# Where TensorE multiplies two groups of exponentials with V: behind the next unit's scores, or straight behind the output projection and the transposes

## The chip, the cores and the metric

The kernel runs on one core of a Trainium2 chip. The metric is the time of one execution on the device, in microseconds (us); lower is better.

## The reference: what is computed

One layer of cross attention with layer norm, in float32: 8 batches, 112 queries and 375 keys each, width 256, 16 heads of 16 columns.

```python
Q = (query @ Wq.T + bq)       # split into 16 heads of 16
K = (key_value @ Wk.T + bk)
V = (key_value @ Wv.T + bv)
scores = einsum('bhqd,bhkd->bhqk', Q, K) / sqrt(16)
attn = softmax(scores, axis=-1)
context = einsum('bhqk,bhkd->bhqd', attn, V)
x = context @ W_o.T + b_o + query
out = (x - mean(x)) / sqrt(var(x) + 1e-5) * ln_gamma + ln_beta
```

## The kernel before, in words

**Units.** The work of batch i is cut into 12 units (u = 0 to 11). A unit is a group of four heads (u // 3) and a third of the keys (u % 3, 125 keys). Units are counted through as n = 12 i + u. In each unit TensorE makes the shifted scores of the unit, four heads by 112 queries, transposed, into one of two PSUM banks `st_bank` (`shifted_scores`, L973, two matmuls); ScalarE takes their exponentials into one of nine places of `p_tile`, which lies in the tile `pw` (L628). Three units make a group. When its three exponentials are there, `values(b, g)` (L991) multiplies them with V: 12 products, four heads by three thirds of the keys, in a quarter of `pv_bank`'s columns, a head to every 32 rows. V has 16 columns a head and one of ones for the softmax's denominator, so a product loads only 17 columns of weights.

**The maxima.** The shift of the scores is the row maximum of a head. TensorE makes plain scores of one head (`scores_for_max`, L940, one matmul) into one of three banks `mx_bank`; VectorE reduces them (L743). A batch's 16 heads are done one to two batches ahead of its units: `MAX_HEADS` gives each unit one or two heads, the first right behind the unit's shifted scores, the second at the unit's end. `scores_for_max(n)` waits until the maximum of head n - 3 has been read. When all of a batch are there, `transpose_max` (L955) turns them, VectorE splits them in a high and a low part (L748, L750, `take_shift`), and two DMAs on SyncE's queue (L359) put them into `q_stack` as two more rows of the scores' operand. Unit 0 of the batch waits for these DMAs.

**Everything else sits between the units at fixed places**, and each engine runs its own list in order:

- u = 0, from batch 3 on: the output projection of batch i - 3 (`out_project`, L1022); batch 2 has there the bias of V (`bias_of_values`, L1064). VectorE does the layer norm (L776, L778, L780: sum, statistics, their aggregate) in unit 1, between that unit's first and second maximum.
- u = 2, 3, 4: the projection of V for batch i + 2 (`v_project`, L885), taken by ScalarE (L559).
- u = 6, batches 1 to 5: the transposes of the finished products of batch i - 1 (`transpose_o`, L1002), from batch 2 on ahead of them `transpose_max` with the transposes of the normalised rows (`norm_columns`, L1010) in the same PSUM bank. Batch 0 has `transpose_max` at u = 8, batch 1 at u = 7. From batch 2 on ScalarE copies the normalised rows out of that bank (L619) behind the exponential of unit 7.
- u = 8 and 10, batches 1 to 4 (9 and 11 in batch 0): the projection of K for batch i + 3 (`k_project`, L885). It writes the bank in which the transposes before it lie, and so first waits for their readers: `claim` looks up the last job of the bank in `JOBS` and its reader in `last_read`, for `transpose_max` that copy of ScalarE (`o_normT_ready`), or in the first batches VectorE's split (`shift_ready`).

**The products.** Up to unit 74 they come in pairs of groups, at u = 1 (groups 2 and 3 of the batch before) and at u = 7 (groups 0 and 1 of this batch), 24 products each time. `shifted_scores(n)` waits for the exponential of unit n - 2, `values` for that of its last unit. ScalarE copies `pv_bank` out (L603, `take_o`) behind the exponential of unit 1.

Of the kernel before, what the change touches and what calls it, by code (L numbers as in the profile page):

```python
# [32 lines left out]
NC = 3  # L33
# [3 lines left out]
NG = H // 4  # L37
# [20 lines left out]
HALF = UNITS // 2  # L58
# [44 lines left out]
def build(nc, x_nat, xT, ctxT, wT, woT, b_cols, bv_cols, b_o, gamma, beta, out):  # L103
    ctx = ExitStack()
    with ctx:
# [93 lines left out]
        SINGLE = UNITS * (B - 2) + NC  # L199
# [3 lines left out]
        def pv_of(b, g):  # L203
            return pv_bank if b < B - 1 or g != NG // 2 else mx_bank[2]
# [663 lines left out]
        def _(pe):  # L868
            def claim(*job):

                m, n = m_job(*job)
                if n >= 1:
                    kind, *at = JOBS[m][n - 1]
                    done, count = last_read[kind](*at)
                    pe.wait_ge(done, count)
                return m_bank[m], m_full[m]
# [81 lines left out]
            def shifted_scores(i, u):  # L958
                n, g, c = UNITS * i + u, u // NC, u % NC
                qk = q_stack_of(i)  # L960
                if i == 0 and u % HALF == 0:
                    pe.wait_ge(half_in[u // HALF], 32)
                if i >= 1 and u == 0:
                    pe.wait_ge(shift_in[i % 2], 32 * ((i + 1) // 2))
                if n < WIDE + 2:
                    if n >= 2:
                        pe.wait_ge(exp_done, n - 1)
                elif n < WIDE + len(wide_ring):
                    pe.wait_ge(max_read, B * H)
                else:  # L970
                    pe.wait_ge(exp_done, n - len(wide_ring) + 1)
                for k in range(2):
                    last = nc.tensor.matmul(st_of(n)[0:KC, k * 2 * Q:(k + 1) * 2 * Q],  # L973
                                            k_stack[i % 3][:, 2 * g + k, c * KC:(c + 1) * KC],
                                            q_stack[qk][:, :, q_pair(2 * g + k), i - Q_STACKS[qk][0], :], start=True, stop=True)
                last.then_inc(st_full, 1)

            def values(b, g, chunks=range(NC)):

                pe.wait_ge(exp_done, UNITS * b + NC * g + chunks[-1] + 1)  # L980
                if g == 0 and chunks[0] == 0:
                    pe.wait_ge(v_ready, 2 * b + 2)
                    if b >= 1:
                        pe.wait_ge(o_raw_ready, b)
                if b == B - 1 and g == NG // 2:
                    pe.wait_ge(pv_clear, 2)
                if b == B - 1 and g == NG - 1:
                    pe.wait_ge(last_taken[0], 1)
                for c in chunks:
                    for j in range(4):  # L990
                        last = nc.tensor.matmul(pv_of(b, g)[32 * j:32 * j + VW, g * Q:(g + 1) * Q],  # L991
                                                v_sb[b % VR][0:KC, c, 4 * g + j, :],
                                                p_tile[0:KC, (UNITS * b + NC * g + c) % PR, j, :],
                                                start=(c == 0), stop=(c == NC - 1))
                if chunks[-1] == NC - 1:
                    last.then_inc(pv_done, 1)
# [17 lines left out]
            def transpose_o_norm(b):  # L1014
                dst, full = claim("ONT", b)
                norm_columns(dst, b).then_inc(full, 1)
# [9 lines left out]
            def transpose_last(k):  # L1026

                dst, full = claim("OT_LAST", k)
                pe.wait_ge(last_taken[k], 1)
                if k == 1:  # L1030
                    pe.wait_ge(exp_done, UNITS * B - 2)
                for g in range(LAST[k].start, LAST[k].stop):
                    at = (g - LAST[k].start) * PART
                    last = nc.tensor.transpose(dst[0:Q, at:at + PART], o_raw[(B - 1) % 2][:, g * Q:(g + 1) * Q],
                                               ident[:, :])
                last.then_inc(full, 1)
# [55 lines left out]
            for i in range(B):  # L1092
                for u in range(UNITS):
                    n = UNITS * i + u
                    heads = MAX_HEADS[n]
                    shifted_scores(i, u)
                    for h in heads[:1]:
                        scores_for_max(h)
                    if i == B - 1 and u in (5, 8, 11):
                        values(i, u // NC - 1)  # L1100
                    elif n >= SINGLE and u % NC == 1 + (n > LATE) and not (i == B - 1 and u > 2):
                        values(*divmod(n // NC - 1, NG))
                    elif n < SINGLE and u % HALF == 1 and n > 2:
                        for group in (n // NC - 2, n // NC - 1):
                            values(*divmod(group, NG))
                    if i == 0:
                        for kind, *at in FIRST_JOBS.get(u, ()):
                            projects[kind](*at)
                    if u == U_BIAS and i == 2:
                        bias_of_values()  # L1110
                    if u == U_OUT and i >= 3:
                        out_project(i - 3 if i < B - 1 else B - 3)
                    if u == 2 and i == 6:
                        transpose_o_norm(4)
                    if u == 3 and i == 6:
                        transpose_o(5)
                    if u == 5 and i == 6:
                        out_project(4)
                    if i + 1 < B and u == U_MT[i]:
                        transpose_max(i + 1)  # L1120
                    if u == U_OT and 1 <= i <= 5:
                        transpose_o(i - 1)
                    if u == 4 and i == B - 1:
                        transpose_o(B - 2)
                    if u == 6 and i == B - 1:
                        transpose_o_norm(B - 2)
                    if u == 8 and i == B - 1:
                        out_project(B - 2)
                    if u == UNITS - 1 and i == B - 1:
                        transpose_last(0)  # L1130
                    if i + V_AHEAD < B and u in U_V:
                        v_project(i + V_AHEAD, U_V.index(u))
                    if i + AHEAD < B and u in U_K[min(i, 1)]:
                        k_project(i + AHEAD, U_K[min(i, 1)].index(u))
                    if u == U_Q and i in (1, 2):
                        q_project(3, i - 1)
                    for h in heads[1:]:
                        scores_for_max(h)
# [44 lines left out]
```

## Time and profile before

| what | value |
|---|---|
| runs, median | 143.36 us (142.3 and 144.42) |
| the profiled execution | 144.47 us |
| its span, first to last instruction | 142.6 us |
| TensorE busy (matmuls) | 130.6 us, 92% of the span |
| VectorE busy | 97.2 us, 68% |
| ScalarE busy | 88.3 us, 62% |
| GpSimd busy | 82.3 us, 58% |

The span is what the trace covers; the 1.87 us beyond it lie around the instructions. A row of a timeline gives the start, the time until the last matmul's modelled end, engine, line, operation, the tiles written and read, and, in brackets, how long the engine sat idle before and what ended it. Matmuls overlap, so what one takes of TensorE is best read as the distance from its start to the next one's. A float32 product is recorded as two passes, so 24 products are 48 records.

### The profile page before, as it was taken

The page shows a single profiled execution, that of the slowest core. Times are in us where ns is not written, and L with a number is a line of the kernel's source. Part 1 is how long each engine was busy: PE and PEld are TensorE (multiplying, and loading weights), DVE is VectorE, ACT ScalarE, POOL GpSimd, SP SyncE. Part 2 cuts the span into 40 slices and gives each one's busy share as a digit, 9 for nine tenths or more (in the row PEclk, how much of TensorE's full clock was granted, in tenths as well). Part 3 has the DMA queues.
Part 4 walks back from the last instruction along what each step waited for, and adds up shares of the span by engine and source line. Part 5 has one row for each costly group of instructions (what it writes and reads, how often), then busy time and mean ns, then how long its engine had stood idle before and what let it go on. Part 6 is the DMA issues. An engine that isn't in the chain of part 4 may idle for free.

```text
span 142.6 us, 3936 instructions
## 1 busy us (share of the span) xinstructions
PE 130.6 (92%) x1481; PEld 115.7 (81%) x1481; DVE 97.2 (68%) x226; ACT 88.3 (62%) x179; POOL 82.3 (58%) x105
## 2 busy tenths in 40 slices
PE   4999887499999999998999999999999999999960
PEld 4799766499788978997998989898989888878720
DVE  5986799397865785668559756876687787521532
ACT  3576545238667666758594859583958566788420
POOL 8348899980743672402269994870489106598351
PEclk9999999689999999999999999999999999999999
DMA  4997797690078962453217016641280000011111
GB/s 109 353 341 253 223 296 274 250 291 9 7 181 249 297 173 68 153 179 106 73 56 272 5 42 173 242 168 38 73 301 16 20 23 5 4 37 34 37 29 35
DMA packets 16067, 19.59 MB, mean 137 GB/s; under 512 B 2592, under 2 KB 15456, under 8 KB 16048
## 3 DMA queue, kind: packets, MB, share of 16 engines
q1 hardware_dynamic: 14944, 17.42, 37.8%
q0 software_dynamic: 640, 1.64, 4.5%
q10 hardware_dynamic: 464, 0.28, 0.6%
q8 instruction: 12, 0.20, 0.6%
q14 instruction: 7, 0.06, 0.1%
HBM read 6.30 MB, written 0.92 MB: 51 GB/s over the span
## 4 chain that ended last, share of the span: by engine, by line
PE 78%; SPq 9%; DMA 4%; DVE 3%; issue 2%; ACT 1%; POOLq 0%; DVEq 0%; ACTq 0%
PE m_bank L885 17%; PE st_bank L973 14%; PE mx_bank L940 14%; PE pv_bank L991 14%; SPq L327 6%; PE m_bank L1022 4%; PE mx_bank L1071 3%; DMA q_stack<-shift_half 3%; SPq L268 3%; PE m_bank L1002 2%; DMA q_stack<-shift 2%; PE mx_bank L973 2%; PE m_bank L913 1%; PE m_bank L1010 1%; PE m_bank L1054 1%
## 5 line engine op out<-in xcount | busy, mean ns | idle before, releaser
L743 DVE TENSOR_REDUCE mx<-mx_bank 112x1 f32<-112x375 f32 x128 | 63.8, 541 | 23.4 <-PE mx_bank L940 23.2
L628 ACT ACTIVATE pw<-st_bank 125x448 f32<-125x448 f32 x86 | 45.4, 545 | 22.0 <-PE st_bank L973 21.6
L940 PE MATMUL mx_bank<-k_stack,q_stack 128*112 128x376 f32 x128 | 43.7, 357 | 0.5 <-DVE mx L743 0.5
L973 PE MATMUL st_bank<-q_stack,k_stack 128*125 128x224 f32 x172 | 35.6, 289 | 3.0 <-DMA q_stack<-shift_half 2.6
L973 PEld LDWEIGHTS st_bank<-q_stack,k_stack 128*125 128x125 f32 x172 | 29.4, 191 | 6.1 <-issue 4.0
L940 PEld LDWEIGHTS mx_bank<-k_stack,q_stack 128*112 128x112 f32 x128 | 22.7, 182 | 3.1 <-issue 1.7
L431 POOL TENSOR_TENSOR k_hl<-k_full,k_hl 128x376 fp32r<-128x376 f32 x10 | 10.3, 1032 | 19.8 <-ACT k_hl L549 19.8
L991 PE MATMUL pv_bank<-pw,v_sb 125*17 125x112 f32 x744 | 21.7, 260 | 0.0
L991 PEld LDWEIGHTS pv_bank<-pw,v_sb 125*17 125x17 f32 x744 | 16.6, 97 | 3.2 <-issue 1.7
L405 POOL TENSOR_TENSOR c_hl<-c_raw,c_hl 128x752 fp32r<-128x752 f32 x6 | 11.0, 1840 | 12.7 <-ACT c_hl L520 12.7
L885 PE MATMUL m_bank<-w_hl,c_hl 128*125 128x256 f32 x126 | 18.2, 282 | 0.0
L885 PEld LDWEIGHTS m_bank<-w_hl,c_hl 128*125 128x125 f32 x126 | 17.2, 186 | 0.0
L885 PE MATMUL m_bank<-c_hl,w_hl 128*128 128x376 f32 x84 | 16.6, 335 | 0.3 <-DVE shift L750 0.3
L885 PEld LDWEIGHTS m_bank<-c_hl,w_hl 128*128 128x128 f32 x84 | 14.5, 188 | 0.5 <-DVE shift L750 0.5
L462 POOL TENSOR_SCALAR yo<-z,mv,rstd 112x256 f32<-112x256 f32 x7 | 8.7, 1237 | 0.8
L451 POOL TENSOR_SCALAR var_eps<-mv 112x1 f32<-112x1 f32 x7 | 1.6, 234 | 12.3 <-DVE mv L780 12.3
L559 ACT COPY v_sb<-m_bank 125x512 f32<-125x512 f32 (+1 forms) x14 | 6.8, 482 | 2.4 <-PE m_bank L885 1.9
L545 ACT ACTIVATE k_full<-m_bank,bqk 128x376 f32<-128x376 f32 x10 | 5.8, 575 | 3.8 <-PE m_bank L885 3.8
L520 ACT CAST c_hl<-c_raw 128x752 fp32r<-128x752 f32 x8 | 6.5, 812 | 1.7 <-DMA c_raw<-ctxT 1.7
L1022 PE MATMUL m_bank<-wo,o_normT 128*112 128x256 f32 x28 | 7.4, 388 | 0.0
L603 ACT COPY o_raw<-pv_bank 128x448 f32<-128x448 f32 x7 | 3.7, 533 | 5.5 <-PE pv_bank L991 5.5
L776 DVE TENSOR_TENSOR z<-m_bank,x_space 112x256 f32<-112x256 f32 x7 | 2.9, 416 | 5.0 <-PE m_bank L1022 5.0
(115 smaller groups left out, 176.7 us busy)
## 6 DMA issues: line engine op xcount, KB each, us to landing
k_stack<-k_hl SPq DMA_DIRECT2D x48, 188.0 KB, 2.5
c_raw<-ctxT SPq DMA_DIRECT2D x8, 375.0 KB, 4.1
q_stack<-q_hl SPq DMA_DIRECT2D x9, 112.0 KB, 2.3
x_space<-x_nat SPq DMA_DIRECT2D x4, 224.0 KB, 3.1
out<-yo SPq DMA_DIRECT2D x8, 112.0 KB, 2.0
pw<-wT SPq DMA_DIRECT2D x2, 256.0 KB, 4.7
q_stack<-q_hl POOLq DMA_DIRECT2D x3, 168.0 KB, 2.8
q_stack<-q_hl SPq DMA_DIRECT2D x3, 168.0 KB, 2.9
```

Of the source, the lines that this page charges most:

```text
L327: sp.dma_start(k_stack[b % 3][slot:last + 1:SPREAD, HP * t:HP * (t + 1), :].rearrange("r a n -> r (a n)") .bitcast(F32), k_hl[b % 2][:, pa ...
L405: nc.gpsimd.tensor_tensor(c_hl[b % 2][:, 1, :, :], c_raw[b % 2][:, :, :], c_hl[b % 2][:, 0, :, :].bitcast(F32), op=ALU.subtract).then_inc( ...
L431: nc.gpsimd.tensor_tensor(k_hl[b % 2][:, 1, t, :], k_full[:, t, :], k_hl[b % 2][:, 0, t, :].bitcast(F32), op=ALU.subtract).then_inc(k_lo, 1)
L462: nc.gpsimd.tensor_scalar(yo[b % 2][:, :], z[b % 2][:, :], mv[b % 2][:, 0:1], rstd[:, 0:1], op0=ALU.subtract, op1=ALU.mult).then_inc(y_rea ...
L559: nc.scalar.copy(v_sb[b % VR][0:KC, c0:c0 + chunks, :, 0:DK], src[0:KC, 0:chunks * D].rearrange("p (c h d) -> p c h d", c=chunks, h=H)).th ...
L628: nc.scalar.activation(p_tile[0:KC, n % PR, :, :], st_of(n)[0:KC, 0:4 * Q].rearrange("p (j q) -> p j q", j=4), ACT.Exp, scale=float(DK) ** ...
L743: nc.vector.tensor_reduce(mx[b % 2][:, h % 2, q_pair(h // 2):q_pair(h // 2) + 1], mx_bank[n % MR][0:Q, 0:KV], axis=AX_X, op=ALU.max, negat ...
L885: last = nc.tensor.matmul(dst, lhs(a, e), rhs(c, e), start=(k + e == 0), stop=(k == len(PRODUCTS) - 1 and e == EC - 1))
L940: nc.tensor.matmul(mx_bank[n % MR][0:Q, 0:KVP], q_stack[k][:, side, q_pair(h // 2), b - Q_STACKS[k][0], :], k_stack[b % 3][:, h // 2, :], ...
L973: last = nc.tensor.matmul(st_of(n)[0:KC, k * 2 * Q:(k + 1) * 2 * Q], k_stack[i % 3][:, 2 * g + k, c * KC:(c + 1) * KC], q_stack[qk][:, :, ...
L991: last = nc.tensor.matmul(pv_of(b, g)[32 * j:32 * j + VW, g * Q:(g + 1) * Q], v_sb[b % VR][0:KC, c, 4 * g + j, :], p_tile[0:KC, (UNITS * b ...
L1022: last = nc.tensor.matmul(dst[0:Q, D:2 * D], o_normT[b % 2][:, k, :], wo[:, k, :], start=(k == 0), stop=(k == EC - 1))
```

## The change

The pair of groups moves by nearly one unit: from u = 1 and u = 7, behind that unit's shifted scores and first head, to u = 0 and u = 6, behind the output projection (or the bias) and behind the transposes, ahead of the unit's second head. The condition starts at n > 0; the pair of groups that is multiplied and all products stay the same, and so do the lists of the other engines.

```diff
-                    elif n < SINGLE and u % HALF == 1 and n > 2:
-                        for group in (n // NC - 2, n // NC - 1):
-                            values(*divmod(group, NG))
                     if i == 0:
                         for kind, *at in FIRST_JOBS.get(u, ()):
                             projects[kind](*at)
...
                     if u == UNITS - 1 and i == B - 1:
                         transpose_last(0)
+                    if 0 < n < SINGLE and u % HALF == 0:
+                        for group in (n // NC - 2, n // NC - 1):
+                            values(*divmod(group, NG))
                     if i + V_AHEAD < B and u in U_V:
                         v_project(i + V_AHEAD, U_V.index(u))
```

Twelve places move (n = 6, 12, ..., 72, before n = 7, 13, ..., 73). Three of them, on TensorE. In the rows L973 are a unit's shifted scores, L940 a head's scores for the maximum, L991 the products, L885 a projection.

From the output projection in unit 0 of batch 4 to the head of unit 3, before:

```order
L1022 MATMUL m_bank<-wo,o_normT 112x256 x2
L940 MATMUL mx_bank<-k_stack,q_stack 112x376
L973 MATMUL st_bank<-q_stack,k_stack 125x224 x2
L940 MATMUL mx_bank<-k_stack,q_stack 112x376
L991 MATMUL pv_bank<-pw,v_sb 17x112 x24
L940 MATMUL mx_bank<-k_stack,q_stack 112x376
L973 MATMUL st_bank<-q_stack,k_stack 125x224 x2
L940 MATMUL mx_bank<-k_stack,q_stack 112x376
L885 MATMUL m_bank<-w_hl,c_hl 125x256 x6
L940 MATMUL mx_bank<-k_stack,q_stack 112x376
L973 MATMUL st_bank<-q_stack,k_stack 125x224 x2
L940 MATMUL mx_bank<-k_stack,q_stack 112x376
```

The products stand behind two heads and unit 1's scores. In the changed kernel the same piece reads:

```order
L1022 MATMUL m_bank<-wo,o_normT 112x256 x2
L991 MATMUL pv_bank<-pw,v_sb 17x112 x24
L940 MATMUL mx_bank<-k_stack,q_stack 112x376
L973 MATMUL st_bank<-q_stack,k_stack 125x224 x2
L940 MATMUL mx_bank<-k_stack,q_stack 112x376 x2
L973 MATMUL st_bank<-q_stack,k_stack 125x224 x2
L940 MATMUL mx_bank<-k_stack,q_stack 112x376
L885 MATMUL m_bank<-w_hl,c_hl 125x256 x6
L940 MATMUL mx_bank<-k_stack,q_stack 112x376
L973 MATMUL st_bank<-q_stack,k_stack 125x224 x2
L940 MATMUL mx_bank<-k_stack,q_stack 112x376
```

The products moved to straight behind the projection, ahead of two heads and unit 1's scores that stood before them; two heads now stand side by side, and the projection of V keeps its place.

From the transposes in unit 6 of batch 3 to the projection of K in unit 8, before:

```order
L1010 MATMUL m_bank<-ident,o_norm 128x112 x2
L955 MATMUL m_bank<-ident,mx 16x112
L1002 MATMUL m_bank<-ident,o_raw 112x128 x4
L973 MATMUL st_bank<-q_stack,k_stack 125x224 x2
L940 MATMUL mx_bank<-k_stack,q_stack 112x376
L991 MATMUL pv_bank<-pw,v_sb 17x112 x24
L973 MATMUL st_bank<-q_stack,k_stack 125x224 x2
L940 MATMUL mx_bank<-k_stack,q_stack 112x376
L885 MATMUL m_bank<-c_hl,w_hl 128x376 x6
```

The products stand behind unit 7's scores and head. The same piece in the changed kernel:

```order
L1010 MATMUL m_bank<-ident,o_norm 128x112 x2
L955 MATMUL m_bank<-ident,mx 16x112
L1002 MATMUL m_bank<-ident,o_raw 112x128 x4
L991 MATMUL pv_bank<-pw,v_sb 17x112 x24
L973 MATMUL st_bank<-q_stack,k_stack 125x224 x2
L940 MATMUL mx_bank<-k_stack,q_stack 112x376
L973 MATMUL st_bank<-q_stack,k_stack 125x224 x2
L940 MATMUL mx_bank<-k_stack,q_stack 112x376
L885 MATMUL m_bank<-c_hl,w_hl 128x376 x6
```

Unit 7's scores and its head stand behind the products instead of ahead of them; the projection of K keeps its place.

From the second projection of Q in unit 6 of batch 0 to the transpose of the maxima in unit 8, before:

```order
L885 MATMUL m_bank<-q_stack,w_hl 128x336 x6
L940 MATMUL mx_bank<-k_stack,q_stack 112x376
L973 MATMUL st_bank<-q_stack,k_stack 125x224 x2
L940 MATMUL mx_bank<-k_stack,q_stack 112x376
L991 MATMUL pv_bank<-pw,v_sb 17x112 x24
L940 MATMUL mx_bank<-k_stack,q_stack 112x376
L973 MATMUL st_bank<-q_stack,k_stack 125x224 x2
L940 MATMUL mx_bank<-k_stack,q_stack 112x376
L955 MATMUL m_bank<-ident,mx 16x112
```

Two heads, with unit 8's scores, stand between the products and the transpose. In the changed kernel:

```order
L885 MATMUL m_bank<-q_stack,w_hl 128x336 x6
L991 MATMUL pv_bank<-pw,v_sb 17x112 x24
L940 MATMUL mx_bank<-k_stack,q_stack 112x376
L973 MATMUL st_bank<-q_stack,k_stack 125x224 x2
L940 MATMUL mx_bank<-k_stack,q_stack 112x376 x2
L973 MATMUL st_bank<-q_stack,k_stack 125x224 x2
L940 MATMUL mx_bank<-k_stack,q_stack 112x376
L955 MATMUL m_bank<-ident,mx 16x112
```

The products moved ahead of two heads and unit 7's scores, so four heads now lie between them and the transpose of the maxima.

## Rows read from the trace of the kernel before

**Rows 1.** Timeline of TensorE's weight loads, batch 3, unit 7 (brackets: idle before)

```profile
82.43 1.09 PEld L991 LDWEIGHTS pv_bank<-pw,v_sb 125*17 125x17 f32 x48 [0.19 <-issue]
```

**Rows 2.** Timeline of TensorE's matmuls, batch 4, units 0 to 3

```profile
88.79 0.53 PE L940 MATMUL mx_bank<-k_stack,q_stack 128*112 128x376 f32 x1
...
89.36 0.34 PE L940 MATMUL mx_bank<-k_stack,q_stack 128*112 128x376 f32 x1
89.63 1.34 PE L991 MATMUL pv_bank<-pw,v_sb 125*17 125x112 f32 x48
90.91 0.42 PE L940 MATMUL mx_bank<-k_stack,q_stack 128*112 128x376 f32 x1
...
92.64 0.33 PE L940 MATMUL mx_bank<-k_stack,q_stack 128*112 128x376 f32 x1
92.81 0.40 PE L885 MATMUL m_bank<-w_hl,c_hl 128*125 128x256 f32 x2
```

**Rows 3.** Timeline of TensorE's matmuls, the last group of batch 7

```profile
134.76 0.32 PE L1034 MATMUL st_bank<-ident,o_raw 128*112 128x128 f32 x1
135.01 0.39 PE L991 MATMUL pv_bank<-pw,v_sb 125*17 125x112 f32 x8
```

**Rows 4.** Timeline of TensorE's matmuls, batch 3, units 6 to 8

```profile
81.52 0.60 PE L1002 MATMUL m_bank<-ident,o_raw 128*112 128x128 f32 x4
81.87 0.46 PE L973 MATMUL st_bank<-q_stack,k_stack 128*125 128x224 f32 x2
...
82.43 1.34 PE L991 MATMUL pv_bank<-pw,v_sb 125*17 125x112 f32 x48
83.71 0.48 PE L973 MATMUL st_bank<-q_stack,k_stack 128*125 128x224 f32 x2
...
84.20 1.19 PE L885 MATMUL m_bank<-c_hl,w_hl 128*128 128x376 f32 x6
```

**Rows 5.** Timeline of VectorE, batch 4, units 0 to 3

```profile
89.35 1.00 DVE L743 TENSOR_REDUCE mx<-mx_bank 112x1 f32<-112x375 f32 x2 [0.57 <-PE mx_bank L940]
90.27 0.42 DVE L776 TENSOR_TENSOR z<-m_bank,x_space 112x256 f32<-112x256 f32 x1
...
91.37 1.00 DVE L743 TENSOR_REDUCE mx<-mx_bank 112x1 f32<-112x375 f32 x2
```

**Rows 6.** Timeline of TensorE's matmuls, batch 0 from unit 6, unit 0 of batch 1

```profile
36.06 0.34 PE L940 MATMUL mx_bank<-k_stack,q_stack 128*112 128x376 f32 x1
...
37.98 0.42 PE L940 MATMUL mx_bank<-k_stack,q_stack 128*112 128x376 f32 x1
...
39.13 0.26 PE L955 MATMUL m_bank<-ident,mx 112*16 112x112 f32 x1 [0.34 <-DVE mx L743]
...
42.99 0.48 PE L973 MATMUL st_bank<-q_stack,k_stack 128*125 128x224 f32 x2 [0.37 <-DMA q_stack<-shift]
```

**Rows 7.** Timeline of VectorE, batch 0, units 7 and 8

```profile
37.35 0.56 DVE L700 SCALAR_TENSOR_TENSOR q_hl<-m_bank,bqk,q_hl 128x336 fp32r<-128x336 f32 x1
38.44 1.00 DVE L743 TENSOR_REDUCE mx<-mx_bank 112x1 f32<-112x375 f32 x2 [0.53 <-PE mx_bank L940]
39.42 0.26 DVE L748 CAST shift<-m_bank 16x112 fp32r<-16x112 f32 x1
```

**Rows 8.** Timeline of ScalarE, end of batch 3 and unit 0 of batch 4

```profile
88.41 0.97 ACT L628 ACTIVATE pw<-st_bank 125x448 f32<-125x448 f32 x2
```

**Rows 9.** Timeline of ScalarE, batch 3, units 7 and 8

```profile
82.81 0.34 ACT L619 COPY o_normT<-m_bank 128x224 f32<-128x224 f32 x1
84.23 0.55 ACT L628 ACTIVATE pw<-st_bank 125x448 f32<-125x448 f32 x1 [1.08 <-PE st_bank L973]
```

**Rows 10.** Timeline of TensorE's matmuls, batch 1, units 7 and 8

```profile
50.99 0.46 PE L973 MATMUL st_bank<-q_stack,k_stack 128*125 128x224 f32 x2
...
53.73 1.29 PE L885 MATMUL m_bank<-c_hl,w_hl 128*128 128x376 f32 x6 [0.26 <-DVE shift L750]
```

**Rows 11.** Busy time by stretch: length, busy us of each engine, granted clock, DMA

```profile
26.00:28.00 2.00, 1.23 (x5) 1.25 (x6) 0.15 (x1) 0.38 (x1) 2.00 (x2) 0.56 0.82 295
```

## The prediction, made before the changed kernel was run

> **What bounds the kernel now.** I read the page first, then the timelines of TensorE, VectorE and ScalarE side by side around the moved products. The page (its busy times stand in the table above) has TensorE busy for 92% of the span, VectorE for 68% and ScalarE for 62%: TensorE is a stream of matmuls with little idle time. So a change of order can pay only if a matmul takes less room in that stream behind another neighbour, and it costs whatever makes TensorE wait. The other engines have slack on average, but they get their work from TensorE in small portions: a portion that comes late comes back as a wait, if TensorE asks for the answer soon. That is what I look for at each of the twelve places. They are of four kinds; I work out one of each in the rows and carry it to the others.
>
> **What the products cost where they stand.** In the stream matmuls overlap, and the next weights are loaded under the running matmul. Ahead of the products they aren't: the weight loads sat idle for 0.19 us there [rows 1]. Behind the products nothing changes, a head or scores follow either way. Ahead of them it does: today they follow a head, in future the projection or the transposes.
>
> In unit 0 the head behind the projection takes 0.36 us of the stream (88.79 to 89.15) where a head elsewhere takes 0.17 (92.64 to 92.81) [rows 2]: 0.19 for coming behind the projection. Another 0.1 goes when the products follow a head (89.36 to 89.63, 0.27 for a head). Both are saved, together 0.28 to 0.29, and the price of the products behind a projection is paid, which no row shows. Its bounds: nothing, or the whole 0.36 of the head that stands there now. The nearest row is the one place with products behind a transpose: from that transpose to the products 0.25 us (134.76 to 135.01) [rows 3], where four transposes in a row take 0.35 (81.52 to 81.87) [rows 4], 0.09 each, so 0.16. For the projection, whose pass is twice as wide, I take 0.28: gain 0, at best 0.28, at worst a loss of 0.08. Behind the transposes of unit 6 the two saved entries (the scores' behind the transposes, the products' behind the head) are some 0.09 each, 0.18, against those 0.16: gain 0.02, at best 0.18. So the stream itself becomes shorter by 0.1 us in sum, at best by five times 0.28 and five times 0.18, 2.3 us.
>
> By a rule of the Trainium skill (TensorE: Matmul & The Clock Gate, the step on LDWEIGHTS in "Step-by-step: what each phase is for") TensorE's queue pulls the next weight load ahead of running matmuls when the rows of the array don't conflict or when it goes to the background buffer. If it did so here, the entry would be free and the 2.3 us would be had; the idle 0.19 us ahead of the products speaks against it. That is the first rival.
>
> **Unit 0 of batches 3, 4 and 5: the layer norm comes late.** Take batch 4, and call the heads of units 0 to 3 a b, c d, e f, g. VectorE's list is a, b, c, layer norm, d, e, f, g, and TensorE may make g only when the maximum of d is read (three banks). Before, b and c are made ahead of the products: VectorE reduces both and does the whole layer norm under the 1.28 us of products [rows 2, 5]. d starts at 91.37, ends at 91.9, and g at 92.64 has 0.7 us to spare. Now b and c come behind the products, and under them VectorE has nothing to do. Let the products end at E. Then b's maximum starts at E + 0.46 (as 37.98 to 38.44 [rows 6, 7]), c's 0.46 later, and from c to d it is 1.56 (c at 89.81, second of two from 89.35; d at 91.37 [rows 5]): d starts at E + 2.48 and ends at E + 3.02, and g can be made at E + 3.1. TensorE itself gets there at E + 2.36: the 1.73 from 90.91 to 92.64 [rows 2], two more heads at 0.17, scores of some 0.2 and under 0.1 of waiting for b. It waits 0.75 us, with everything behind it on TensorE. E: the products start when the projection and their entry are over, about 89.07, which is also when the exponential of unit 11 is there. This is the wait the change adds: the row holds two exponentials from 88.41 on, each 0.55 long, so the first is done at 88.96, and with 0.1 for the signal that is 89.06 [rows 8]; it costs nothing, but takes away the chance of starting earlier. E = 90.35, against 90.91 before. So g is made at 93.45, before at 92.64: **0.8 us lost**. Batch 5 is built alike (0.8), batch 3 may save part of the entry, if its exponential is there earlier: 0.7, bounds 0.45 and 0.8. Together **2.3**, bounds 1.9 and 2.5.
>
> **Unit 6 of batches 2, 3 and 4: the projection of K waits for ScalarE.** Take batch 3. The projection of K at 84.20 needs the bank that ScalarE empties by the copy at 82.81, done at 83.15 [rows 4, 9]: a us to spare. That copy stands behind the exponential of unit 7, and unit 7's scores now come behind the products. The products start where those scores stood, at 81.87, plus 0.16 for their entry, and end at 83.31; scores there have their exponential started 0.52 us later (83.71 to 84.23) [rows 4, 9], at 83.83; the copy starts 0.45 into it (the next on ScalarE), at 84.27, takes 0.34, and with 0.1 for the signal K starts at 84.7, without the entry at 84.55. Lost: **0.35 to 0.5**, I take 0.4. Three places: **1.2**, bounds 0.9 and 1.6. Batch 5 has no K to project; the copy comes late there too, and delays the exponentials behind it: 0.2, an estimate between 0 and the 0.4 of the others.
>
> **Unit 6 of batches 0 and 1: VectorE's split of the maxima comes late.** In batch 0 the products now take the place right behind the projection of Q, at 36.15, until 37.43; the head that was made at 36.06 follows them, then all that stood between [rows 6]. Its maximum starts at 37.89; behind it VectorE has a head, a low part of Q (0.56) [rows 7], a head and the next head: 0.46 + 0.46 + 0.56 to the head that the transpose waits for, which starts at 39.37 and not at 38.44, so the transpose comes at 40.05 and not at 39.13, and the split at 40.35 and not at 39.42. From there split, DMA and unit 0 of batch 1 are a chain without slack: TensorE waited for that DMA at 42.99 already [rows 6]. **0.9 us lost**, bounds 0.8 and 1.0. In batch 1 the head of unit 7 comes behind the products, which start at 50.99 (the transposes' end) plus 0 to 0.16; with the scores between, it is made at 52.6 to 52.75, its maximum starts 0.46 later, the split 0.46 after that and takes 0.56, so K starts at 54.1 to 54.3, not at 53.73, where it waits for that split already [rows 10]: **0.45 lost**, bounds 0.3 and 0.55.
>
> **Unit 0 of batches 1, 2 and 6.** Without a layer norm only the first head of unit 2 waits a little for b's maximum (E + 1.0 and the signal against E + 1.02): 0.1 each, for batch 2 against a gain of 0 to 0.28: 0.1 and 0, bounds 0 to 0.2 and -0.25 to 0.1. Batch 6 has the layer norm but no head g; there ScalarE's copy of the products now comes behind a later exponential of unit 1, and the transposes of unit 3 wait for it: 0.3, an estimate between 0 and the 0.5 of one exponential [rows 8].
>
> **The sum:** 2.3 + 1.2 + 0.2 + 0.9 + 0.45 + 0.1 + 0 + 0.3 = 5.45 us, bounds 3.6 (1.9 + 0.9 + 0 + 0.8 + 0.3 + 0 - 0.25 + 0) and 7.0 (2.5 + 1.6 + 0.4 + 1.0 + 0.55 + 0.2 + 0.1 + 0.5 = 6.85, rounded up). The places don't make up for one another: each loss ends on TensorE, and between them it has hardly any idle time in which a delay could vanish. I round down to 5.2, since at two places I took a signal time of 0.1 on top. The profiled execution would go from 144.47 to 149.7; it is 1.1 above the median of the runs shown, 143.36, and the difference lies in the whole, not in a stage that is touched, so from the median: **148.5 us**, 3.6% slower. A measurement of this kernel can tell about 2%, here 2.9 us, from no change.
>
> **Rivals.** 1. *The entry is free and the waits are hidden.* Then the stream gets shorter by 2.3 us: 141.1, 1.6% faster, not slower. For it speaks that VectorE and ScalarE are idle for a third of the time; against it the idle weight loads [rows 1], and that d, the copy and the split have in-order lists. It decides where d's maximum ends before TensorE asks for g, that is if E + 3.02 came to under E + 2.3. Chance 0.07, and 0.06 that only some 2.1 us of the losses arrive, 145.5. 2. *Only VectorE's places count*: ScalarE's copy is done in time, since exponentials start earlier than I have them. Then 1.2 + 0.2 fall away: 147.1. Chance 0.15. 3. *The clock falls.* In batch 0 TensorE would now sit idle for about 1.4 us ahead of the transpose of the maxima and again ahead of batch 1. Ahead of the first unit it sits idle too, and behind that the granted clock stood at 0.56 from 26 to 28 us, with 1.23 of 2 us busy [rows 11], near the lower of its two levels, 1.2 GHz. At that level until the products of batch 1, some 2 us of stream would take 1 to 1.5 us more: 149.8. Against it: the idle time comes in two parts, with units 8 to 11 at work between. Chance 0.1.
>
> **How the numbers follow.** Forecast 148.5: 0.62. Rival 2: 0.15. Rival 3: 0.1. Rival 1: 0.07, its half way 0.06. The low end of the range goes below rival 2 to the lower bound of the sum less a part of the spread of the runs shown, 143.36 + 3.6 - 0.8 = 146.1; the high end is the upper bound, 143.36 + 7.0 = 150.4, which takes in rival 3. Outside are rival 1 and its half way, 0.13. Slower by over 2% is all above 146.2: forecast, rivals 2 and 3 with a little less, 0.84. Same: 0.13. Faster: 0.03, for a free entry at more places than I count.
>
> **What would show it.** In batch 4 VectorE idles under the products of unit 0, d's maximum starts about 2.5 us after the products' end, and the projection of V in unit 3 starts some 0.75 us after TensorE was ready, its wait put down to VectorE's L743. In units 8 of batches 2 to 4 the first matmul of K follows ScalarE's L619, with 0.4 us of idle. The transpose of the maxima in batch 0 follows the products' end by 2.6 us. The weight loads idle 0.1 to 0.2 us ahead of the products behind projection and transposes; if they don't, the entry was sized wrong. I am wrong if g or K start without a wait.

## The result, and the profile after

The changed kernel takes 150.08 us (median of 11 runs, 149.67 to 152.33), the kernel before, run beside it on the same chip, 143.46 (median of 10, 142.02 to 145.34). The ratio is **1.050, interval 1.046 to 1.054**: 7.2 us slower. The ratio compares fast runs alone; the medians, 6.6 us apart, also hold runs in a slower state that either kernel shows at times. The forecast was 148.5.

The span of the profiled executions went from 142.6 to 147.9 us, only 5.3 more. The start-up ahead of unit 6 of batch 0, which the change doesn't touch, differs from run to run (34.75 us before, 32.70 after, up to 36.2 in the kernels below). So I compare stretches: from the first shifted scores (L973) of unit 0 of a batch to those of the next. For batch 0 the stretch begins with unit 6, for batch 6 it ends at the first scores of unit 5. What lies behind takes 21.9 us in both kernels.

| us | batch 0 | 1 | 2 | 3 | 4 | 5 | 6 | sum |
|---|---|---|---|---|---|---|---|---|
| before | 8.24 | 14.84 | 15.45 | 14.30 | 14.35 | 12.79 | 5.89 | 85.86 |
| after | 9.85 | 15.43 | 16.14 | 15.63 | 15.70 | 13.83 | 6.62 | 93.20 |
| lost | 1.61 | 0.59 | 0.69 | 1.33 | 1.35 | 1.04 | 0.73 | 7.34 |

The 7.34 us agree with the 7.2 of the ratio. Stretches that a kernel leaves alone repeat within 0.1 us, batch 0's within 0.2, so they tell more than whole times.

Busy time by stretch, over all seven stretches of the changed kernel (length; busy us and instructions of TensorE, its weight loads, VectorE, ScalarE, GpSimd; granted clock, DMA):

```profile
32.70:125.90 93.20, 87.49 (x1071) 76.85 (x1070) 61.20 (x143) 57.86 (x120) 42.78 (x64) 1.00 0.36 112
```

Before, the same 1071 matmuls had 84.50 of 85.85 us busy. TensorE's idle time went from 1.35 to 5.71, 4.36 us more. The other 3.0 us count as busy, though the matmuls are the same. In part they are waits too: a matmul's row runs to its modelled end, some 0.16 us past the point where the next could have started. A wait of 0.48 us (K, below) so shows as idle for 0.32. The change makes seven new waits (three for L743, three for L619, one for L776): 1.1 us. The rest of the 3.0 is not taken apart here; starting again behind a wait, some 0.1 us each time (K, below), is in it.

What TensorE waited for, after (us in all, times, longest); left out is what lies in the start-up or behind the stretches, or did not change:

```profile
PE mx_bank L940 <- DVE mx L743: 1.7, 4, 0.5
PE st_bank L973 <- DMA q_stack<-shift: 1.1, 1, 1.1
PE m_bank L955 <- DVE mx L743: 1.0, 1, 1.0
PE m_bank L885 <- ACT o_normT L619: 0.9, 3, 0.3
...
PE m_bank L885 <- DVE shift L750: 0.6, 1, 0.6
...
PE m_bank L1010 <- DVE z L776: 0.4, 1, 0.4
```

Before, the first three and the fifth came to 0.5 (one wait, which lies outside the stretches in both kernels), 0.4, 0.3 and 0.3; the waits for L619 and L776 weren't there. Five of these six the prediction names; the last it doesn't.

**Unit 0 of batch 4** (answers to [rows 2, 5]). TensorE's matmuls, with the products (L991) behind the projection:

```profile
91.25 1.34 PE L991 MATMUL pv_bank<-pw,v_sb 125*17 125x112 f32 x48
92.53 0.43 PE L940 MATMUL mx_bank<-k_stack,q_stack 128*112 128x376 f32 x1
...
94.73 0.37 PE L973 MATMUL st_bank<-q_stack,k_stack 128*125 128x224 f32 x2
95.50 0.42 PE L940 MATMUL mx_bank<-k_stack,q_stack 128*112 128x376 f32 x1 [0.39 <-DVE mx L743]
```

VectorE beside them:

```profile
93.00 1.00 DVE L743 TENSOR_REDUCE mx<-mx_bank 112x1 f32<-112x375 f32 x2 [2.04 <-PE mx_bank L940]
93.92 0.41 DVE L776 TENSOR_TENSOR z<-m_bank,x_space 112x256 f32<-112x256 f32 x1
...
94.93 1.43 DVE L743 TENSOR_REDUCE mx<-mx_bank 112x1 f32<-112x375 f32 x3
```

VectorE sits idle for 2.04 us through the products, then has two maxima and the whole layer norm ahead of d's maximum. The products end at E = 92.53: d starts at E + 2.40 (forecast 2.48), g is made at E + 2.97 (forecast 3.1).

**Unit 8 of batch 3** (answers to [rows 4, 9]). TensorE:

```profile
83.13 0.60 PE L1002 MATMUL m_bank<-ident,o_raw 128*112 128x128 f32 x4
83.66 1.34 PE L991 MATMUL pv_bank<-pw,v_sb 125*17 125x112 f32 x48
...
85.63 0.33 PE L940 MATMUL mx_bank<-k_stack,q_stack 128*112 128x376 f32 x1
86.28 1.29 PE L885 MATMUL m_bank<-c_hl,w_hl 128*128 128x376 f32 x6 [0.32 <-ACT o_normT L619]
87.41 0.33 PE L940 MATMUL mx_bank<-k_stack,q_stack 128*112 128x376 f32 x1
```

The same stretch of ScalarE:

```profile
85.45 0.54 ACT L628 ACTIVATE pw<-st_bank 125x448 f32<-125x448 f32 x1 [1.38 <-PE st_bank L973]
85.89 0.34 ACT L619 COPY o_normT<-m_bank 128x224 f32<-128x224 f32 x1
```

The head ahead of K takes 0.17, so K could have started at 85.80; it starts at 86.28, behind the copy: 0.48 us. And K's six passes then take 1.13 us to the next matmul, where they take 1.02 without a wait (e4, below): another 0.1.

**Batch 0 and unit 0 of batch 1** (answers to [rows 6, 7]). The chain that ended last:

```profile
38.23 0.26 DVE shift L748
...
38.51 0.59 SPq L359
...
39.15 3.36 DMA q_stack<-shift
...
42.55 0.48 PE st_bank L973 x2
```

The split came 0.84 us later, counted from unit 6 (5.52 in place of 4.68). But from the split to the scores it is now 4.33 us, in place of 3.57: the DMA itself took 3.36, in the same chain before 2.60. This is the 0.76 that the forecast lacks.

**Batch 6**, TensorE:

```profile
123.04 0.43 PE L940 MATMUL mx_bank<-k_stack,q_stack 128*112 128x376 f32 x1
123.83 0.41 PE L1010 MATMUL m_bank<-ident,o_norm 112*128 112x112 f32 x2 [0.36 <-DVE z L776]
```

VectorE:

```profile
122.44 1.00 DVE L743 TENSOR_REDUCE mx<-mx_bank 112x1 f32<-112x375 f32 x2 [1.94 <-PE mx_bank L940]
123.36 0.42 DVE L776 TENSOR_TENSOR z<-m_bank,x_space 112x256 f32<-112x256 f32 x1
```

The transposes of the normalised rows (L1010) go into the bank out of which VectorE reads the projection for the layer norm. That sum now comes behind two late maxima, and TensorE stands before the bank.

**The entry to the products** (answers to [rows 1]). TensorE's weight loads behind the transposes and behind the projection:

```profile
83.66 1.09 PEld L991 LDWEIGHTS pv_bank<-pw,v_sb 125*17 125x17 f32 x48 [0.17 <-issue]
...
91.25 1.09 PEld L991 LDWEIGHTS pv_bank<-pw,v_sb 125*17 125x17 f32 x48 [0.34 <-ACT pw L628]
```

And behind the projection in unit 0 of batch 3:

```profile
75.47 1.09 PEld L991 LDWEIGHTS pv_bank<-pw,v_sb 125*17 125x17 f32 x48 [0.34 <-issue]
```

The products do pay an entry at the new places: idle weight loads of 0.17 and 0.34 us. The 0.34 is not the wait for the exponential that the row of batch 4 names, as in batch 3 it is just as long without one.

### The profile page after: what moved, and what is told of

Its sections match the earlier page's. It is cut to its first block, busy times and chain, and to the rows that moved or that the text cites. A ratio compares the mean times of both kernels' runs of the same rounds, so it can differ in the third digit from the quotient of the medians.

```text
span 147.9 us, 3936 instructions
## 1 busy us (share of the span) xinstructions
PE 132.9 (90%) x1481; PEld 114.9 (78%) x1481; DVE 96.5 (65%) x226; ACT 86.8 (59%) x179; POOL 82.2 (56%) x105
## 4 chain that ended last, share of the span: by engine, by line
PE 67%; DVE 11%; SPq 9%; DMA 4%; issue 3%; ACT 2%; ACTq 1%; POOLq 0%; DVEq 0%
PE m_bank L885 15%; PE pv_bank L991 14%; PE st_bank L973 11%; PE mx_bank L940 11%; DVE mx L743 6%; SPq L327 5%; PE m_bank L1022 4%; PE mx_bank L1071 3%; SPq L268 2%; DMA q_stack<-shift 2%; PE m_bank L1002 2%; PE mx_bank L973 2%; PE m_bank L913 1%; DMA q_stack<-shift_half 1%; PE m_bank L1010 1%
## 5 line engine op out<-in xcount | busy, mean ns | idle before, releaser
L743 DVE TENSOR_REDUCE mx<-mx_bank 112x1 f32<-112x375 f32 x128 | 63.1, 540 | 30.5 <-PE mx_bank L940 30.0
L940 PE MATMUL mx_bank<-k_stack,q_stack 128*112 128x376 f32 x128 | 42.2, 352 | 1.7 <-DVE mx L743 1.7
L973 PE MATMUL st_bank<-q_stack,k_stack 128*125 128x224 f32 x172 | 34.6, 283 | 2.5 <-DMA q_stack<-shift 1.1
L973 PEld LDWEIGHTS st_bank<-q_stack,k_stack 128*125 128x125 f32 x172 | 28.8, 186 | 6.1 <-issue 2.6
L940 PEld LDWEIGHTS mx_bank<-k_stack,q_stack 128*112 128x112 f32 x128 | 21.6, 176 | 5.3 <-DVE mx L743 3.0
L991 PE MATMUL pv_bank<-pw,v_sb 125*17 125x112 f32 x744 | 21.7, 260 | 0.0
L991 PEld LDWEIGHTS pv_bank<-pw,v_sb 125*17 125x17 f32 x744 | 16.6, 97 | 4.0 <-ACT pw L628 1.7
L885 PE MATMUL m_bank<-c_hl,w_hl 128*128 128x376 f32 x84 | 16.9, 338 | 1.6 <-ACT o_normT L619 0.9
L885 PE MATMUL m_bank<-w_hl,c_hl 128*125 128x256 f32 x126 | 18.1, 282 | 0.0
L885 PEld LDWEIGHTS m_bank<-w_hl,c_hl 128*125 128x125 f32 x126 | 17.1, 186 | 0.0
L885 PEld LDWEIGHTS m_bank<-c_hl,w_hl 128*128 128x128 f32 x84 | 14.3, 188 | 2.6 <-ACT o_normT L619 1.7
L776 DVE TENSOR_TENSOR z<-m_bank,x_space 112x256 f32<-112x256 f32 x7 | 2.9, 416 | 5.0 <-PE m_bank L1022 5.0
L628 ACT ACTIVATE pw<-mx_bank 125x448 f32<-125x448 f32 x10 | 5.3, 556 | 1.4 <-PE mx_bank L973 1.4
```

The lines of the kernel that those rows point to most:

```text
L628: nc.scalar.activation(p_tile[0:KC, n % PR, :, :], st_of(n)[0:KC, 0:4 * Q].rearrange("p (j q) -> p j q", j=4), ACT.Exp, scale=float(DK) ** ...
L743: nc.vector.tensor_reduce(mx[b % 2][:, h % 2, q_pair(h // 2):q_pair(h // 2) + 1], mx_bank[n % MR][0:Q, 0:KV], axis=AX_X, op=ALU.max, negat ...
L885: last = nc.tensor.matmul(dst, lhs(a, e), rhs(c, e), start=(k + e == 0), stop=(k == len(PRODUCTS) - 1 and e == EC - 1))
L940: nc.tensor.matmul(mx_bank[n % MR][0:Q, 0:KVP], q_stack[k][:, side, q_pair(h // 2), b - Q_STACKS[k][0], :], k_stack[b % 3][:, h // 2, :], ...
```

## The experiments

The theory: the loss is made of waits, one at each place, each on an in-order list that the moved products hold up (VectorE's, ScalarE's, a DMA queue), and the places add up. The rival, for all of them: something common to the twelve, as the entry to the products, costs some 0.6 us a place (7.34 by 12), and the waits only show it. Diffs are against the changed kernel, if nothing else is said; gains and losses are those of the stretches.

**Half of the move.** e1_unit0 moves the products of unit 0 alone, e2_unit6 those of unit 6 alone:

```diff
+                    elif n < SINGLE and u == HALF + 1:      # e1; in e2: u == 1 and n > 2
+                        for group in (n // NC - 2, n // NC - 1):
+                            values(*divmod(group, NG))
...
-                    if 0 < n < SINGLE and u % HALF == 0:
+                    if 0 < n < SINGLE and u == 0:           # e2: n < SINGLE and u == HALF
```

> Only the six places of unit 0 move, those of unit 6 stay behind unit 7's scores. Theory (each place costs its own wait on TensorE, and the costs add up): the trace of the changed kernel gives unit 0 of batches 1 to 6 some 0.19, 0.13, 0.77, 0.78, 0.74 and 0.72 us, 3.3 us in sum, so 1.023 times the kernel before. Rival (the two moves hurt each other: a delay made in unit 0 is what unit 6 then runs into): clearly under 3.3 us here, and under 7.3 together with the run of unit 6 alone.

> Only the six places of unit 6 move, those of unit 0 stay behind unit 1's scores. Theory: batches 0 to 5 cost 1.6, 0.44, 0.57, 0.56, 0.57 and 0.31 us, 4.05 us in sum, so 1.028 times the kernel before. If the 0.76 us that the first batch lost behind the split of the maxima (the split to the first scores of batch 1: 3.57 us before, 4.33 now) is chance of that execution, 3.3 us and 1.023, and that stretch is near 3.6 here.

Measured: e1 145.93 us, ratio 1.022 (1.016 to 1.027); e2 147.15, 1.032 (1.024 to 1.041). Lost against before, batch 0 to 6:

| | 0 | 1 | 2 | 3 | 4 | 5 | 6 | sum |
|---|---|---|---|---|---|---|---|---|
| e1 | -0.07 | 0.13 | 0.11 | 0.74 | 0.76 | 0.73 | 0.72 | 3.13 |
| e2 | 1.76 | 0.40 | 0.58 | 0.58 | 0.57 | 0.30 | 0.02 | 4.20 |

Together 7.33, the whole 7.34: the places add. And they are unequal, from 0.1 to 1.8 us for the same 24 products, which speaks against one common price.

**The layer norm out of the way.** In e3_norm VectorE does the layer norm of batches 3 to 5 behind unit 1's second maximum:

```diff
-                    if u == U_OUT + 1 and i >= 3:
+                    if u == U_OUT + 1 and i >= 6:
                         layer_norm(i - 3 if i < B - 1 else B - 3)
...
                         head_max(n)
+                    if u == U_OUT + 1 and 3 <= i < 6:
+                        layer_norm(i - 3)
```

> The changed kernel, but in batches 3 to 5 VectorE does the layer norm behind unit 1's second head instead of ahead of it. Theory (head g waits for d, which waits for the layer norm): the wait of 0.36 to 0.39 us ahead of the head of unit 3 goes, with its restart some 0.55 each, 1.6 us in sum, 0.989 times the changed kernel. Rival (VectorE is late there because the heads come in a bunch, whatever the layer norm does): the wait stays, and moves to the next head.

Measured: 0.63, 0.65 and 0.57 us back, 1.85 in all. The whole time (149.27 us, ratio 1.038, 1.028 to 1.048, in place of 1.050) fits that, 1.7 us by the ratio, but its interval is too wide to show it. TensorE at the same place (e3's lines are two higher):

```profile
97.66 0.37 PE L975 MATMUL st_bank<-q_stack,k_stack 128*125 128x224 f32 x2
97.87 0.33 PE L942 MATMUL mx_bank<-k_stack,q_stack 128*112 128x376 f32 x1
98.04 0.76 PE L887 MATMUL m_bank<-w_hl,c_hl 128*125 128x256 f32 x5
```

VectorE:

```profile
95.92 1.46 DVE L743 TENSOR_REDUCE mx<-mx_bank 112x1 f32<-112x375 f32 x3 [2.04 <-PE mx_bank L942]
97.29 0.41 DVE L776 TENSOR_TENSOR z<-m_bank,x_space 112x256 f32<-112x256 f32 x1
```

Three maxima in a row, then the layer norm, and g is made without a wait, 0.21 behind the scores (0.77 in the changed kernel). The idle 2.04 us under the products are still there and cost nothing by themselves.

**The copy ahead of the exponential.** In e4_copy ScalarE makes the copy L619 of batches 2 to 5 one exponential earlier:

```diff
-                    if i + 1 < B and u == min(U_MT[i] + 1, UNITS - 1):
+                    if i + 1 < B and u == U_MT[i] + (not 2 <= i <= 5):
```

> The changed kernel, but in batches 2 to 5 ScalarE copies the normalised rows out of the bank behind the exponential of unit 6, ahead of that of unit 7. Theory (K's projection waits for that copy, and the copy for unit 7's scores): the wait of 0.31 to 0.32 us ahead of K in unit 8 of batches 2 to 4 goes, with its restart some 0.5 each, 1.5 us in sum, 0.99 times the changed kernel. Rival (K waits for ScalarE's exponentials in any order): no change within 0.3 us.

Measured: 0.58, 0.60, 0.59 and 0.24 us back, 2.0 in all; ratio 1.035 (1.025 to 1.044). TensorE:

```profile
85.31 1.19 PE L885 MATMUL m_bank<-c_hl,w_hl 128*128 128x376 f32 x6
86.33 0.33 PE L940 MATMUL mx_bank<-k_stack,q_stack 128*112 128x376 f32 x1
```

The wait is gone, and the passes of K take 1.02 us again. All that these places had lost is back: 1.77 us in batches 2 to 4, where 1.5 were expected, and 0.24 in batch 5.

**GpSimd's DMAs held back.** In e5_dma GpSimd issues its three DMAs of Q only when the two DMAs of the shift have landed:

```diff
                 if i == 0:
+                    pool.wait_ge(shift_in[1], 32)
                     stack_q(pool, 2, 1)
```

> The changed kernel, but GpSimd issues its three DMAs of the low and high parts of Q for batches 3 to 5 (side 1) only when the two DMAs of the shift for batch 1 have landed. Theory (in batch 0 these DMAs, which the move also put off, run beside the shift's and slow them): from the split to the first scores of batch 1 it takes 3.6 us or less and not 4.33, 0.76 us less in all, 0.995 times the changed kernel. Rival (the landing time varies by itself, or is set by SyncE's own queue): it stays at 4.3.

Measured: 1.21 us of batch 0's 1.61 back (expected 0.76), nothing elsewhere; ratio 1.044 (1.040 to 1.049). GpSimd in the changed kernel:

```profile
37.88 1.52 POOL L268 DMA_DIRECT2D q_stack<-q_hl  x3 [1.96 <-issue]
```

SyncE's queue there:

```profile
38.51 1.30 SPq L359 DMA_DIRECT2D q_stack<-shift  x2
```

The issues of the shift's two DMAs in the changed kernel (KB each, median us to landing):

```profile
q_stack<-shift SPq DMA_DIRECT2D x2, 7.0 KB, 3.1
```

And in e5:

```profile
q_stack<-shift SPq DMA_DIRECT2D x2, 7.0 KB, 1.8
```

Two DMAs of 7 KB each take 3.1 us beside three of 168 KB from GpSimd, and 1.8 without them. In e5 TensorE makes unit 0's scores 3.13 us behind the split, as soon as its own stream gets there (e5's lines are one higher):

```profile
38.98 1.19 PE L886 MATMUL m_bank<-c_hl,w_hl 128*128 128x376 f32 x6
...
41.91 0.45 PE L974 MATMUL st_bank<-q_stack,k_stack 128*125 128x224 f32 x2
```

That 3.13 is less than the 3.57 of the kernel before, so this collision was there already, and the change made it worse: GpSimd waits for a low part of Q (L700), which stands on VectorE behind the moved maxima. It came 1.47 us later, counted from unit 6, the split only 0.84. So GpSimd's DMAs, which were issued 1.25 us ahead of the shift's (38.47 and 39.72), are now 0.63 ahead, and more of them lies beside it. It is not chance of one execution: from the split to the scores it takes 4.28 to 4.53 us in the six kernels that move the first place and hold nothing (the changed kernel, e2, e3, e4, e7, e9), 3.49 to 3.58 in the four that leave it (before, e1, e6, e8), and 3.12 or 3.13 in the three that hold GpSimd's DMAs (e5, e10, e11).

**The first and the last place.** e6_first leaves the products of n = 6 at their old place, e7_last those of n = 72:

```diff
+                    elif n == HALF + 1:                     # e7: n == SINGLE - 2
+                        for group in (n // NC - 2, n // NC - 1):
+                            values(*divmod(group, NG))
...
-                    if 0 < n < SINGLE and u % HALF == 0:
+                    if HALF < n < SINGLE and u % HALF == 0: # e7: 0 < n < SINGLE - NC
```

> The changed kernel, but the first of the twelve places, in batch 0, stays behind unit 7's scores. Theory: the 1.6 us that batch 0 lost come back, 0.84 of them in VectorE's list and 0.76 in the shift's DMAs, 0.989 times the changed kernel. If only the first part is real, 0.84 us and 0.994.

> The changed kernel, but the last of the twelve places, unit 0 of batch 6, stays behind unit 1's scores. Theory: 0.7 us come back, 0.995 times the changed kernel, since the transposes of unit 2 no longer wait for VectorE's first step of the layer norm (0.36 us in the changed kernel), which reads the bank that they write. Rival (that wait only takes the place of ScalarE's lateness): 0.3 us or less.

Measured: e6 1.66 us back in batch 0, ratio 1.039 (1.033 to 1.044). e7 0.71 back in batch 6; its whole time, 150.66, scatters too much to show that (149.09 to 151.47). Batches 0 and 6 each have one place, and each place carries the whole of its stretch's loss.

**All three mends, without the first and the last place.** e8_all puts e3, e4, e6 and e7 together:

> Of the changed kernel ten places, without the first and the last; with the layer norm behind unit 1's second head in batches 3 to 5 and ScalarE's copy behind the exponential of unit 6 in batches 2 to 5. Theory (the costs add up): 7.3 less 1.6, 0.7, 1.6 and 1.5 leaves 1.9 us, 1.013 times the kernel before. If a free entry of the products behind the projection or the transposes were worth something once the waits are gone, it would be at or below the kernel before.

Measured: 143.91 us, ratio 1.009 (1.005 to 1.013); lost against before: 0.02, 0.59, 0.10, 0.13, 0.11, 0.23, 0.02, in sum 1.21. In batch 1 K still waits for the split, which none of the mends touches. In batches 2 to 4 no wait shows as idle any more, and six moved places gain nothing: some 0.1 us a batch is still lost. In batch 4 it lies in unit 2, which takes 1.37 us to the scores of unit 3, in place of 1.26. Units 0 and 1 together take 3.60 in both kernels, units 6 to 8 4.56 and 4.55: there the entry that is saved and the one that is paid make up for each other. Unit 2 of batch 4 on TensorE (e8's lines there are two higher):

```profile
90.28 0.37 PE L975 MATMUL st_bank<-q_stack,k_stack 128*125 128x224 f32 x2
90.52 0.42 PE L942 MATMUL mx_bank<-k_stack,q_stack 128*112 128x376 f32 x1
```

VectorE beside it:

```profile
89.92 1.46 DVE L743 TENSOR_REDUCE mx<-mx_bank 112x1 f32<-112x375 f32 x3 [2.04 <-PE mx_bank L942]
```

Unit 2's first head (90.52) starts 0.05 us behind the end of b's maximum, the first of the three (from 89.92, 0.55 long). That is the short wait that the prediction has at 0.1 us for batches 1 and 2.

**The layer norm under the products.** In e9_under VectorE does the layer norm of batches 3 to 6 one unit earlier, so that it lies beside the products:

```diff
-                    if u == U_OUT + 1 and i >= 3:
+                    if u == U_OUT + (i == B - 1) and i >= 3:
```

> The changed kernel, but in batches 3 to 6 VectorE does the layer norm in unit 0, behind the first head and ahead of the second, where it stands idle under the moved products. Theory (the layer norm cost something only because it stood behind a head that came behind the products): in batches 3 to 5 0.6 us come back each, as with the layer norm behind the second head (0.63, 0.65 and 0.57), and in batch 6 the wait of the transposes for its first step goes too: 0.7 us there. Rival for batch 6 (ScalarE, late by the copy of the products, is the next to be waited for): 0.3 us or less there.

Measured: 147.82 us, ratio 1.037 (1.032 to 1.041); 0.61, 0.63 and 0.63 back in batches 3 to 5, and 0.49 of 0.73 in batch 6. VectorE in batch 4:

```profile
90.58 0.42 DVE L776 TENSOR_TENSOR z<-m_bank,x_space 112x256 f32<-112x256 f32 x1 [0.39 <-PE m_bank L1022]
...
92.20 2.96 DVE L743 TENSOR_REDUCE mx<-mx_bank 112x1 f32<-112x375 f32 x6 [0.53 <-PE mx_bank L940]
```

The layer norm fills the idle time under the products, and the maxima follow without it. In batch 6 the wait for L776 is gone, two thirds of the loss; The rest is 0.24, and 0.21 of it lies in unit 2 (0.96 us in place of 0.75). There two heads start 0.05 us behind the end of a maximum, as in e8; no run tests that cause.

**Is there a better version?** e10_mended has e9's layer norm, e4's copy and e5's held DMAs, and leaves out the places of n = 6 and 18:

```diff
+                    elif n in (HALF + 1, UNITS + HALF + 1):
+                        for group in (n // NC - 2, n // NC - 1):
+                            values(*divmod(group, NG))
...
-                    if 0 < n < SINGLE and u % HALF == 0:
+                    if n < SINGLE and (n in (UNITS, 2 * UNITS) or (n > 2 * UNITS and u % HALF == 0)):
```

> The changed kernel with ten places (batches 0 and 1 keep unit 7), the layer norm in unit 0 in batches 3 to 6, ScalarE's copy behind unit 6 in batches 2 to 5, and the three DMAs of Q on GpSimd held until the shift has landed. Theory (the moved products gain nothing at any place): stretch by stretch it is at or above the kernel before by 0 to 0.2 us a batch, but for the first, which the held DMAs make up to 0.4 us shorter: 0 to 0.6 us slower in sum, no difference that the times can tell. If the entry were free in spots, batches 2 to 5 would be shorter than before.

e11_hold is the kernel before with e5's one line alone:

> The kernel before with one wait more: GpSimd holds its three DMAs of Q until the shift has landed. Theory: from the split to the first scores of batch 1 it takes 3.1 us as in the changed kernel with that wait, not 3.57, so 0.4 us less in all, 0.997 times the kernel before, which the times can hardly tell; the stretch can. Rival (TensorE isn't there earlier): 0.1 us or nothing.

Measured: e10 143.19 us, ratio 1.004 (1.001 to 1.007). Of its stretches only batch 0 is shorter than before (by 0.44, through the held DMAs), and the others lose 0.12, 0.21, 0.14, 0.11, 0.17 and 0.24. e11 143.27, ratio 0.999 (0.994 to 1.003): batch 0 gains 0.42, all stretches together 0.5, which the whole time can't show. No version with moved products beats the kernel before; the held DMAs help a little without the move.

## Why the prediction was right in its direction and too small

Slower, by waits that end on TensorE at each place and add up: that held. The sum, 5.45 before I rounded it, should have been 7.34. Of the 1.9 us between them batch 0 makes up 0.7, K's wait 0.5 and batch 6 0.4. By the ratio the change takes the 143.36 to 150.5; the range ended at 150.4, from an upper bound of 7.0. Its terms:

| term | forecast | measured |
|---|---|---|
| unit 0 of batches 3, 4, 5 | 2.3 (1.9 to 2.5) | 2.23 |
| unit 6 of batches 2, 3, 4 | 1.2 (0.9 to 1.6) | 1.73 |
| unit 6 of batch 5 | 0.2 (0 to 0.4) | 0.30 |
| batch 0 | 0.9 (0.8 to 1.0) | 1.61 to 1.76 |
| unit 6 of batch 1 | 0.45 (0.3 to 0.55) | 0.40 |
| unit 0 of batches 1, 2 | 0.1 and 0 | 0.13 and 0.11 |
| unit 0 of batch 6 | 0.3 (0 to 0.5) | 0.72 |

- **The layer norm** was right in mechanism; the time came from counting VectorE's list from the products' end. Its size came out right partly by luck. In batch 4, counted from unit 0's scores, g is made 0.68 us later than before (5.75 in place of 5.07), where I had 0.8; the rest of the 0.76 that e1 lost there is starting again behind the wait, which I had left out.
- **Batch 0 is the step that failed.** I wrote that from the split on "split, DMA and unit 0 of batch 1 are a chain without slack", and moved the chain as a rigid piece. VectorE's part of it was right (0.84 against 0.9). But the DMA's length depends on what else the queues carry, and the same delay on VectorE moved GpSimd's DMAs of Q too, and by more: 0.76 us more. I had gone along VectorE's list past that low part of Q, and did not ask who waits for it.
- **Batch 6** was priced by the wrong waiter. I took ScalarE's copy of the products, 0 to 0.5 us; what TensorE waits for first is the bank that VectorE's sum for the layer norm reads. The claim of a bank by its last reader stood in the kernel's words, and I used it for K only. e9 shows that this wait is two thirds of the 0.72.
- **K behind ScalarE's copy**: the wait of 0.48 is inside the 0.35 to 0.5 that I worked out, but I took 0.4, and left out the 0.1 us that TensorE loses at starting again (1.13 against 1.02 for the six passes). Three places with 0.58 in place of 0.4 are 0.5 us.
- **Batch 1** was right: K waits 0.61 for the split, in place of 0.26 [rows 10]. In e10, which leaves out this place, it waits 0.25 again, and the batch loses 0.12 in place of 0.59. TensorE in the changed kernel:

```profile
50.33 0.60 PE L1002 MATMUL m_bank<-ident,o_raw 128*112 128x128 f32 x4
50.86 1.34 PE L991 MATMUL pv_bank<-pw,v_sb 125*17 125x112 f32 x48
...
53.89 1.29 PE L885 MATMUL m_bank<-c_hl,w_hl 128*128 128x376 f32 x6 [0.61 <-DVE shift L750]
```

- **Rounding 5.45 down to 5.2** had no ground: what I had counted twice, two signals of 0.1, was less than what three of the terms had left out.
- **The entry**: four transposes take 0.35 without it [rows 4] and 0.53 here (50.33 to 50.86), so 0.18, where I took 0.16. The gain of next to nothing that I took held, as e8 shows (3.60 us in both kernels for units 0 and 1 of batch 4). The idle 0.17 and 0.34 us of the weight loads say what [rows 1] said. By the rule of the Trainium skill weighed ahead (TensorE: Matmul & The Clock Gate, LDWEIGHTS in "Step-by-step: what each phase is for") a weight load is pulled ahead of running matmuls if the row groups don't conflict or if it goes to the background buffer. The entry was free at neither place, so this trace does not show the load pulled ahead there; which condition was lacking, no run shows.
- **Rivals.** The first (a free entry, waits hidden) and the second (ScalarE's copy in time) are refuted by e8 and e4. The third, a fall of the clock in batch 0, did not happen. Two of the stretches by time (length, busy us of the engines, granted clock, DMA):

```profile
36.00:38.00 2.00, 1.01 (x8) 0.67 (x6) 2.00 (x5) 1.09 (x2) 0.12 (x1) 1.00 0.00 0
40.00:42.00 2.00, 1.41 (x9) 1.10 (x8) 1.00 (x2) 1.97 (x5) 0.99 (x1) 1.00 0.86 220
```

TensorE is busy for 1.01 and 1.41 of 2 us, and the granted clock stays at 1.00, the upper of its two levels. That the whole came near that rival's 149.8 is chance.

## What to carry to other kernels

When a block of an in-order stream moves, take each other engine's list from the block's end on and ask of every item that comes late, also of those that one only passes on the way, who waits for it: here a low part of Q that starts DMAs, and a sum that holds a bank. A DMA at the end of a chain has no fixed length: look at what else is in flight at the new moment. A long block on one engine may be what covers another engine's work, as the products covered VectorE's maxima and layer norm before the change. The other neighbour in TensorE's own stream gained nothing here, even where the waits were mended.

## What the runs showed of the hardware

- Two DMAs of 7 KB each took 1.8 us from issue to landing without GpSimd's beside them (e5, e10, e11), 2.8 and 3.1 (before and after) beside GpSimd's three of 168 KB, whose first was issued 1.25 and 0.63 us ahead of them. What inside the DMA engines sets this order of service stays open.
- Behind idle times of 0.31 and 0.32 us (K in batches 2 to 4 of the changed kernel) TensorE's six matmuls took 1.13 to 1.14 us to their successor, without a wait (e4) 1.02 to 1.03: each of these waits cost some 0.1 us more than its length.
